# Moving VectorE's softmax shifts behind the divisions in a two-layer conditioned transformer

## The diff under test

The shifts of sequences 2 and 3 stand ahead of the loop. Inside it each of the four passes does its two divisions first; in the first two passes the shifts of the sequences two groups further on (4 and 5, then 6 and 7) come next; the additions of down tile and projection follow. Three statistics of the next block's tiles move from the second pass to the first.

```diff
                 def meanwhile(g):
 
-                    if g == 2 and st.nxt:
+                    if g == 1 and st.nxt:
                         for t in range(NT - 1):
                             tile_stats_a(n + 1, t)
...
+                shift(n, 2)
+                shift(n, 3)
                 for g in range(1, BS // 2 + 1):
-                    if g < BS // 2:
-                        shift(n, 2 * g)
-                        shift(n, 2 * g + 1)
-                    elif st.nxt:
+                    if g == BS // 2 and st.nxt:
                         modulate_a(*st.nxt, m)
                     divide(n, 2 * g - 2)
                     divide(n, 2 * g - 1)
+                    if g < BS // 2 - 1:
+                        shift(n, 2 * g + 2)
+                    if g < BS // 2 - 1:
+                        shift(n, 2 * g + 3)
                     if st.mlp and g > 1:
                         add_down(m, lm, bm, g - 2)
                     meanwhile(g)
```

## What the kernel has to compute

```python
# layer 0
mod = jax.nn.silu(condition) @ Wada + bada
sh_a, sc_a, gt_a, sh_m, sc_m, gt_m = jnp.split(mod, 6, axis=1)
xm = _layernorm(x, g1, be1) * (1.0 + sc_a[:, None, :]) + sh_a[:, None, :]
x = x + gt_a[:, None, :] * _attention(xm, Wqkv, Wproj, bproj)
xm = _layernorm(x, g2, be2) * (1.0 + sc_m[:, None, :]) + sh_m[:, None, :]
h = jax.nn.gelu(xm @ W1 + b1, approximate=False)
x = x + gt_m[:, None, :] * (h @ W2 + b2)
# layer 1
normed = _adaln(x, cond, w_adaln1, b_adaln1)
scores = jnp.einsum('blhd,bmhd->bhlm', q, k) / scale
scores = jnp.where(key_padding_mask[:, None, None, :], -jnp.inf, scores)
attn = jax.nn.softmax(scores, axis=-1)
attn_out = jnp.einsum('bhlm,bmhd->blhd', attn, v).reshape(B, L, D)
x = x + attn_out @ wo.T + bo
normed = _adaln(x, cond, w_adaln2, b_adaln2)
x = x + jax.nn.gelu(normed @ w1.T + b1, approximate=False) @ w2.T + b2
```

## Where the time went without the edit

| what | value |
|---|---|
| time, median of 3 runs (lowest, highest) | 925.15 us (922.94, 925.41) |
| the profiled execution, its span | 925.28 us, 923.5 us |
| mean granted TensorE clock | 0.982 |
| PE busy | 862.2 us (93%), 7500 matmuls |
| DVE busy | 615.7 us (67%) |
| ACT busy | 558.9 us (61%) |
| POOL busy | 373.5 us (40%) |
| chain that ended last | PE 63%, ACT 14%, DVE 12%, issue 9% |

### One profiled run, no edit

The page is one execution under the profiler, slowest core; times in us unless marked ns, Lnnn a source line. Parts: engine busy times, 40 slices in busy tenths (PEclk is TensorE's granted clock), DMA queues, the critical chain, the costliest instruction groups (busy, mean ns, idle before and its releaser), DMA issues.

```text
span 923.5 us, 19790 instructions
## 1 busy us (share of the span) xinstructions
PE 862.2 (93%) x7500; PEld 738.1 (80%) x7500; DVE 615.7 (67%) x1606; ACT 558.9 (61%) x1025; POOL 373.5 (40%) x404
## 2 busy tenths in 40 slices
PE   5969999999999999999999999999999999999978
PEld 4747887888888788887878878787888878888867
DVE  5787585876857588585866847576584857658450
ACT  3435749375584847659386584937567493856734
POOL 3242716336181643708346171513415161332524
PEclk9968999999999999999999999999999999999989
DMA  9301012030300203030120301001010100100000
GB/s 312 87 1 46 2 41 87 1 92 1 92 2 24 69 1 92 2 92 1 47 72 2 95 2 50 1 2 49 2 50 1 50 1 2 50 1 24 2 24 23
DMA packets 32975, 36.87 MB, mean 40 GB/s; under 512 B 2224, under 2 KB 30640, under 8 KB 32880
## 3 DMA queue, kind: packets, MB, share of 16 engines
q1 hardware_dynamic: 32880, 35.60, 13.2%
HBM read 27.08 MB, written 8.52 MB: 39 GB/s over the span
## 4 chain that ended last, share of the span: by engine, by line
PE 63%; ACT 14%; DVE 12%; issue 9%; DMA 1%; POOLq 0%; POOL 0%; SPq 0%; DVEq 0%; ACTq 0%
PE bank_l L483 14%; PE bank_l L351 11%; PE bank_t L351 8%; PE bank_o L448 6%; PE bank_s L351 5%; ACT probs L911 4%; ACT hid_full L932 4%; DVE row_max L713 3%; PE bank_o L437 3%; PE bank_s L408 3%; PE bank_o L351 2%; ACT L932 2%; PE bank_o L442 2%; DVE x_attn L739 2%; PE bank_l L465 2%
## 5 line engine op out<-in xcount | busy, mean ns | idle before, releaser
L1095 POOL TENSOR_TENSOR hid_lo<-hid_full,hid_hi 128x512 fp32r<-128x512 f32 x128 | 162.8, 1298 | 56.5 <-ACT hid_hi L944 56.1
L483 PE MATMUL bank_l<-w_hi,hid_hi 128*128 128x256 f32 x480 | 146.8, 306 | 0.0
L483 PE MATMUL bank_l<-w_hi,hid_lo 128*128 128x256 f32 x480 | 134.2, 280 | 0.0
L483 PE MATMUL bank_l<-w_lo,hid_hi 128*128 128x256 f32 x480 | 134.1, 279 | 0.0
L911 ACT ACTIVATE probs<-probs 128x512 f32<-128x512 f32 x128 | 77.3, 628 | 59.9 <-DVE probs L716 59.0
L916 ACT ACTIVATE probsT<-bank_t 128x512 f32<-128x512 f32 x128 | 69.4, 592 | 70.6 <-PE bank_t L421 70.6
L713 DVE TENSOR_REDUCE row_max<-bank_s 128x8 f32<-128x512 f32 x128 | 87.2, 682 | 31.9 <-PE bank_s L408 31.4
L1058 POOL TENSOR_TENSOR rstd_m<-ve_m,half_neg 128x3 f32<-128x3 f32 (+1 forms) x32 | 23.3, 727 | 203.3 <-DVE ve_m L616 203.3
L483 PEld LDWEIGHTS bank_l<-w_hi,hid_hi 128*128 128x128 f32 x480 | 92.1, 192 | 3.1
L351 PE MATMUL bank_l<-xm_hi,w_hi 128*128 128x512 f32 x192 | 83.0, 432 | 9.1 <-ACT hid_full L932 9.1
L716 DVE TENSOR_TENSOR probs<-bank_s,row_max 128x512 f32<-128x512 f32 x128 | 88.5, 691 | 4.4
(11 more groups left out here) (142 smaller groups left out, 1955.3 us busy)
## 6 DMA issues: line engine op xcount, KB each, us to landing
x_in<-in_x SPq DMA_DIRECT2D x8, 512.0 KB, 6.9
gate_a<-gate_table SPq DMA_DIRECT2D x16, 256.0 KB, 4.0
gate_m<-gate_table SPq DMA_DIRECT2D x16, 256.0 KB, 5.2
between_layers<-x_attn SPq DMA_DIRECT2D x8, 512.0 KB, 6.0
x_in<-between_layers SPq DMA_DIRECT2D x8, 512.0 KB, 4.8
out<-x_attn SPq DMA_DIRECT2D x7, 512.0 KB, 3.3
stage<-in_w SPq DMA_DIRECT2D x2, 1024.0 KB, 9.9
early<-in_wada SPq DMA_DIRECT2D x1, 1024.0 KB, 8.1
```

Source lines behind the costliest of these rows:

```text
L483: mm = pe.matmul(bank[:, 0:D], hid[x][:, c, t * P:(t + 1) * P], w2[w][:, c, :], start=(c == x == w == 0), stop=(c == MC - 1 and x == 1))
L1095: pool.tensor_tensor(hid[1][:, c, :], hid_full[:, c % 4, :], hid[0][:, c, :].bitcast(F32), ALU.subtract).then_inc(hid_lo_done, 1)
```

## Measured

New time over old: 0.9712, so faster.

The changed kernel takes 898.20 us (median of 4 runs, 897.75 to 898.27) against 925.28 us for the kernel before in the same comparison. The ratio is 0.9712, 95% interval 0.9695 to 0.9729: 27.1 us faster. The profiled execution has a span of 896.0 us.

What follows compares the result with a forecast made beforehand. TensorE was taken as the bound where the change acts: 19.0 us of waits plus 16 times 0.39 us hidden in transposes is 25 us, less about 2 to 3 us of new waits; 925 less 23 gives 902 us, range 896 to 912.

Steps and rivals of the forecast that it cites:

- The bound: TensorE, 93% busy; its longest recurring wait, attention transposes for VectorE's division, 19.0 us, was to vanish.
- count of the waits: Attention transposes waiting for VectorE's division: 16 waits, one in each attention step, 19.0 us together.
- The landing time: Last quotient in a typical attention step: near 448.3, PV ending at 447.72, ahead of PE being ready at 448.61.
- 2.94 us of slack: VectorE idle time ending the stretch before the projection's addition; the two moved shifts, 2.65 us, were to go into that stretch.
- The hidden part: Pair of attention transposes: 0.77 us instead of 0.38 unhindered; 16 times 0.39 us to be gained beyond the 19.0 us wait.
- new waits for normalised tiles: Small PE waits for normalised tiles, the last still behind a projection: about 2 to 3 us lost back.
- The other side: Early shifts delay the projection's addition, PE waits before the next PV: about 1 us a step net, 940 us; slower 0.03.

## Looking back

### Why the prediction was right

**The bound.** The prediction said that TensorE bounds the kernel and that its longest recurring wait is that of the attention transposes for VectorE's divisions, which come late because the shifts of sequences 6 and 7 stand ahead of them in the third of the four passes. That is the main cause of the result: the wait went from 19.0 us in 16 waits to 1.8 us in 2. With only the shifts of sequences 6 and 7 moved, the kernel took 902.76 us, 22.4 of the 27.1 us. With those two put back and all else kept it took 919.95 us, and the wait was 19.7 us. The shifts of 6 and 7 stood between the second projection's addition and the divisions of sequences 4 and 5, and taking them out of there makes most of the gain. The prediction's count of the waits was off: not one in each attention step, but two in step 0, one in each of steps 1 to 14 (1.4 us in layer 0, 0.9 us in layer 1) and none in the last.

**The rival.** The prediction didn't weigh another way to gain. The shifts also feed ScalarE's exponentials, whose wait fell from 59.0 to 6.6 us, the most striking change of any wait in the trace. It isn't what pays: with the shifts early (ScalarE's wait again 6.6 us) but divisions 4 and 5 placed behind a down tile and a normalisation, the kernel took 908.61 us. The steps were then shorter than in the kernel before by as much as the last quotient landed earlier behind the start of PV, TensorE's product of probabilities and values: 0.50 us in the last step of layer 0 (3.31 against 3.81 us), 0.85 us in steps 10 to 14 (2.45 against 3.30 us). Only in step 8, where the normalisation now meets GpSimd's work ahead of the divisions, do the two differ (the quotients 1.19 us later, the step 0.25 us shorter). ScalarE's idle time was off the critical path.

**The landing time.** The prediction put the last quotient 0.57 us behind the end of PV, by an earlier pair in the same step, and ahead of the transposes. It landed 0.58 us behind (430.65 against 430.07) and 0.16 us ahead. It added that the down tile's addition would be done before the projection. In this step, the last of layer 0, it wasn't: the addition took 1.46 us instead of 0.42 to 0.48, beside GpSimd's work on layer 1's weights, and ended at 427.26, behind the projection's end at 426.78. The 2.94 us of slack were used up, without making PE wait.

**The hidden part.** The prediction counted 0.39 us a step beyond the profile's wait, since the pair of transposes took 0.77 us instead of 0.38. It was there: in this step the way from PV through the transposes shrank by 1.94 us, of which the profile's wait names 1.40, the transposes 0.39, and 0.15 us are idle time that no wait names. In step 0 it was missing: the pairs took 0.91 us before and still 0.77 and 0.92 us after.

**The size: 23 us forecast, 27.1 measured.** The mis-sized terms, by the lengths of the steps (each one block's attention with the MLP of the block before it):

- The ordinary steps gained more than the forecast's 1.58 us on average in layer 0 and a little less in layer 1: 2.06 us in each of steps 2 to 6, 1.43 us in each of steps 10 to 14. 0.14 us of the layer-0 figure comes from shifts 4 and 5 and the statistics, which with shifts 6 and 7 put back still shortened these steps by 0.15 us, and did nothing in layer 1. That part lies in the second pass, where in the kernel before the last scores wait for the shift of sequence 5: those scores start 0.06 us behind its end (219.73 and 219.67 in step 3), and the way from PV to the attention transposes is 3.91 to 3.93 us in steps 2 to 6, against 3.79 in the changed kernel and in layer 1. VectorE and then PE of the kernel before:

```profile
218.98 0.69 DVE L716 TENSOR_TENSOR probs<-bank_s,row_max 128x512 f32<-128x512 f32 x1
```

```profile
219.73 0.39 PE L403 MATMUL bank_s<-causal,both_halves 64*128 64x512 bf16 x2
```

- Step 0, without an MLP, gained 3.70 us, where its two waits for quotients (3.0 us before, 1.8 us after) let one expect little more than 1. Another wait, 1.8 us for shifts 4 and 5 before the last scores, went too, but the waits for normalised tiles and for the projection's addition grew, and the named waits of the step add up to 11.2 us before and 11.5 us after. What fell is TensorE's busy time, from 45.71 to 41.78 us for the same 374 matmuls, while the mean granted clock of the step rose from 0.79 to 0.87. So this gain is one of the clock, for which the prediction's sum has no term. With the new order in this step alone the kernel took 921.65 us, 3.5 us less.
- Step 1 gained 3.46 us, 1.40 more than the steps behind it. In the kernel before, the granted clock is 0.57 in the 4 us from 120 us on; in the changed kernel it is 1.00 at the same place. It isn't settled what triggers the fall, and with one trace for each kernel not even that it belongs to the order of the calls: with the new order in step 0 alone it stayed, and with shifts 6 and 7 put back it was gone although the wait of 1.37 us before it remained.
- The forecast 2 to 3 us of new waits for normalised tiles came, 3.5 us in all, but not as one small wait in every step: 2.4 us are in step 0, the rest nearly all in step 8, which got 0.92 us longer. There GpSimd writes the low part of layer 1's first MLP weights. In the changed kernel the three normalisations begin while it still runs; in the kernel before they begin just behind it. VectorE and GpSimd of the changed kernel, then of the kernel before:

```profile
484.97 3.08 DVE L622 TENSOR_SCALAR xn<-x_in,mv_a,rstd_a 128x256 f32<-128x256 f32 x3
```

```profile
482.39 4.87 POOL L1086 TENSOR_TENSOR w_lo<-stage,w_hi 128x1024 fp32r<-128x1024 f32 x2
```

```profile
506.89 1.05 DVE L622 TENSOR_SCALAR xn<-x_in,mv_a,rstd_a 128x256 f32<-128x256 f32 x3
```

```profile
501.99 4.70 POOL L1083 TENSOR_TENSOR w_lo<-stage,w_hi 128x1024 fp32r<-128x1024 f32 x2
```

Three tiles take 3.08 us instead of 1.05, and the last two of them end only behind GpSimd's 487.26. PE waits for them and then runs for a while at a lower clock, 0.50 from 489 to 492 us. The waiting row, and the window behind it, in the changed kernel, and then the window behind the same wait with only the shifts of 6 and 7 moved:

```profile
488.11 0.87 PE L337 MATMUL bank_s<-ident,xn 128*128 128x128 f32 x6 [1.93 <-DVE xn L622]
```

```profile
490.00:495.00 5.00, 5.00 (x57) 4.73 (x57) 4.08 (x11) 1.67 (x4) 0.00 (x0) 0.77 0.01 3
```

```profile
494.00:499.00 5.00, 5.00 (x62) 4.62 (x63) 4.74 (x12) 1.79 (x4) 0.00 (x0) 1.00 0.01 3
```

There the three tiles took as long (3.09 us) and the wait was 2.22 us, but the clock stayed at 1.00, and step 8 took 54.90 us instead of 55.81. So, as the traces read, the collision cost step 8 its gain, and the fall of the clock the 0.9 us beyond it.

The Trainium skill, in SBUF — State Buffer, section "Who interferes with whom", says that a VectorE `tensor_scalar` in its two-port mode and GpSimd share a port pair as an exclusive lock, the later one being held until the earlier is done. The rows agree: one normalisation took 2.435 us in that stretch, where the median is 0.402. Whether it ran in that mode, the trace doesn't tell. No run here took the GpSimd work away, so this collision is read from the traces and not shown by an experiment.

**The other side.** The prediction saw one way to a slower time: the early shifts would hold back the projection's addition, and PV would wait for it. It happened once, in step 0, where no MLP work covers it: 1.4 us.

### What to carry to other kernels

When an in-order engine serves the bound engine, look at what stands in its queue ahead of the result that the bound engine needs next, and move work with a later deadline into the idle time before it; the position of two shifts, 2.65 us of work in each step, was worth 22.4 of 925 us here. A wait that shrinks most (ScalarE's, by 52 us) needn't be the one that pays; delaying the suspected result alone, with everything else early, tells them apart. Moving work earlier on VectorE also changes what it meets on GpSimd, so look at the steps that have rare work beside them.

### What the runs showed of the hardware

- One fall of TensorE's granted clock to 0.57 over 4 us, with 0.50 from 121 to 123 us (the lower of its two levels, 1.2 GHz), cost 1.4 us (step 1 of the kernel before: 55.88 us, against 54.49 for the like steps). TensorE had just been idle for 1.40 us. The same idle time recurs in steps 2 to 6 of the kernel before, where the clock stays at 1.00 and which all have their regular length. So taking a wait away can return more than the wait, but not predictably.
- VectorE's normalisation of a 128x256 tile took 0.40 us alone and, beside GpSimd subtractions of 128x1024, up to 2.435 us in step 8 and 2.499 us in step 0, while all 128 row maxima over 128x512 from PSUM in the changed kernel took 0.68 to 0.69 us, beside GpSimd's work or not.
